# Reordering expert slots and splitting two more experts' hidden units in a routed-expert kernel

### Which function is being tuned?

```python
hid = relu(einsum('nd,edf->nef', h_flat, exp_w1) + exp_b1)      # 8 experts, 128 -> 512
eout = einsum('nef,efd->ned', hid, exp_w2) + exp_b2             # 512 -> 128
y = einsum('ned,ne->nd', eout, combine)                         # top 2 gates, others 0
x = x + y
# the adapter, then at the end:
out = stack([x0*ct + x1*st, -x0*st + x1*ct, x2*cp + x3*sp, -x2*sp + x3*cp])
```

### What was edited?

The first half's sixth expert moves ahead of the second half's first, and the first half's seventh behind the second half's fourth. Units 4 to 7 (experts 2 and 3 on the first half) take the three-part `output`; for them VectorE makes the high part with a copy, then the low part. The high and low parts of the second-layer weights of experts 2 and 3 are made ahead of the routing, expert 0 gets such parts as well, and others move. The rotation rows are computed after unit 22 in place of unit 14, and their spread is queued three gate loads further on. One memset moves from VectorE to GpSimd.

```diff
@@ -31,9 +31,9 @@
 TOK_EPS = 1e-08
 PI = 3.141592653589793
 FRONT = ((0, 2), (2, 4), (4, 8))
-SLOTS = ((0, 4, 0), (0, 4, 1), (0, 4, 2), (0, 4, 3), (0, 4, 4), (4, 8, 0), (4, 8, 1), (0, 4, 5), (4, 8, 2), (0, 4, 6),
-         (4, 8, 3), (0, 4, 7), (4, 8, 4), (4, 8, 5), (4, 6, 6), (4, 6, 7), (6, 8, 6), (6, 8, 7))
-SECOND = (1, 5, 2, 3, 6, 7, 4)
+SLOTS = ((0, 4, 0), (0, 4, 1), (0, 4, 2), (0, 4, 3), (0, 4, 4), (0, 4, 5), (4, 8, 0), (4, 8, 1), (4, 8, 2), (4, 8, 3),
+         (0, 4, 6), (0, 4, 7), (4, 8, 4), (4, 8, 5), (4, 6, 6), (4, 6, 7), (6, 8, 6), (6, 8, 7))
+SECOND = (2, 3, 0, 1, 4, 5, 6, 7)
 NS = len(SLOTS)
 FIRST_HALF_SLOTS = [s for s, (lo, hi, e) in enumerate(SLOTS) if lo == 0]
 SECOND_HALF_SLOTS = [s for s, (lo, hi, e) in enumerate(SLOTS) if lo > 0]
@@ -41,6 +41,7 @@
 LAST_OF_FIRST = FIRST_HALF_SLOTS[-1]
 LAST_SUMMED = 13
 LAST_ADDED = (NE - 2, NE - 3)
+CAST_UNITS = (4, 5, 6, 7)
 FIRST_SPLIT = 12
 LAST_SPLIT = 28
 NW = 6
@@ -103,12 +104,12 @@
 
 def split_unit(u):
 
-    return FIRST_SPLIT <= u < LAST_SPLIT
+    return u in CAST_UNITS or FIRST_SPLIT <= u < LAST_SPLIT
 
 
 def splits_until(u):
 
-    return min(max(u - FIRST_SPLIT + 1, 0), LAST_SPLIT - FIRST_SPLIT)
+    return sum(split_unit(v) for v in range(u + 1))
 
 
 def build(nc, x_feat, cols, ints, angles, w_l0, w_small, rows, w1, w2, consts, out):
@@ -342,6 +343,7 @@
         w1_lo = sem("w1_lo")
         w2_hi = sem("w2_hi")
         w2_lo = sem("w2_lo")
+        cast_ready = sem("cast_ready")
         hid_mm = sem("hid_mm")
         hid_f = sem("hid_f")
         hid_lo = sem("hid_lo")
@@ -447,7 +449,7 @@
             store_gates(1)
             for s in range(FIRST_OF_SECOND, NS):
                 load_gates(s)
-                if s == FIRST_OF_SECOND + 3:
+                if s == FIRST_OF_SECOND + 6:
                     spread_rotation()
 
             sp.wait_ge(res_ready[0], 1)
@@ -499,10 +501,13 @@
             inverse_root(n1, 4, 8)
             inverse_root(n2, 4, 8)
             add_out(0)
+            add_out(1)
             inverse_root(n3, 4, 8)
-            for s in range(1, 4):
-                add_out(s)
+            add_out(2)
+            add_out(3)
             pick_adapters()
+            pool.wait_ge(adapt_picked, NB)
+            V.memset(gT[A:A + 1, :], 1.0).then_inc(gT_one, 1)
             for s in range(4, LAST_SUMMED):
                 if s != LAST_OF_FIRST:
                     add_out(s)
@@ -594,7 +599,7 @@
                     else:
                         act.wait_ge(hid_used, USE_END[u - NHID])
                 ins = A_(chunk(hid, n), src, ACT.Relu, bias=b)
-                if split_unit(u):
+                if split_unit(u) and u not in CAST_UNITS:
                     if split_unit(u - NBUF):
                         act.wait_ge(hid_used, USE_END[u - NBUF])
                     ins = A_(chunk(hidh, n), src, ACT.Relu, bias=b)
@@ -634,6 +639,8 @@
                     first_high(2)
                     styled(1)
                     first_high(3)
+                    second_high(2)
+                    second_high(3)
                     gate_exp(0)
                 if u == 2:
                     first_high(4)
@@ -644,30 +651,28 @@
                 if u == 7:
                     first_sum(1)
                 if u == 8:
+                    first_high(5)
+                    second_high(0)
+                if u == 9:
                     styled(2)
                     second_high(1)
-                if u == 9:
-                    first_high(5)
                 if u == 10:
+                    second_high(4)
+                if u == 11:
                     gate_exp(1)
                     second_high(5)
-                if u == 11:
-                    second_high(2)
+                if u == 13:
                     turned_gates(1)
                     act.wait_ge(ang_set, 1)
                     A_(trig[:], ang[:], ACT.Sin).then_inc(trig_done, 1)
-                if u == 13:
-                    second_high(3)
-                if u == 14:
+                if u == 16:
+                    adapter_rows(0)
+                if u == 17:
                     first_high(6)
                     second_high(6)
-                if u == 16:
+                if u == 18:
                     first_high(7)
                     second_high(7)
-                    adapter_rows(0)
-                if u == 17:
-                    second_high(4)
-                if u == 18:
                     adapter_rows(1)
                 if u == 20:
                     bring_in(ACT.Gelu)
@@ -945,6 +950,9 @@
                 dve.wait_ge(hid_f, USE_END[u])
                 if split_unit(u - NBUF):
                     dve.wait_ge(hid_used, USE_END[u - NBUF])
+                if u in CAST_UNITS:
+                    V.tensor_copy(hidh[u % NBUF][:], hid[u % NHID]).then_inc(cast_ready, 1)
+                    dve.wait_ge(cast_ready, CAST_UNITS.index(u) + 1)
                 V.tensor_tensor(hidl[u % NBUF][:], hid[u % NHID], hidh[u % NBUF][:].bitcast(F32),
                                 ALU.subtract).then_inc(hid_lo, 1)
 
@@ -1044,6 +1052,8 @@
             V.tensor_tensor(adapt_w[0:A, :, A], adapt_w[0:A, :, A], ws("emb", A), ALU.add).then_inc(adapt_in, 1)
             first_low(2)
             split_styled(1)
+            second_low(2)
+            second_low(3)
             best_logits(0)
             combine(0)
             q2 = first_stats(2)
@@ -1052,45 +1062,49 @@
             second_rows(2, q2)
             q2 = second_stats(2)
             first_low(4)
+            split_hidden(4)
             dve.wait_ge(inv_ready, q2)
             V.scalar_tensor_tensor(nmr[:, gs[1]], n2.mv[:, gs[1], 0], -1.0, n2.inv[:, gs[1]],
                                    ALU.mult, ALU.mult).then_inc(nmr_ready, 1)
             gate_out(0)
+            split_hidden(5)
             gate_out(1)
+            split_hidden(6)
+            split_hidden(7)
             q2 = turned_stats(2)
+            first_low(5)
             style_factors(2, q2)
             gate_out(2)
+            second_low(0)
             split_styled(2)
+            gate_out(3)
             best_logits(1)
+            second_low(1)
             combine(1)
-            second_low(1)
-            first_low(5)
-            second_low(5)
-            gate_out(3)
             domains()
             centered_up()
             reduced_angles()
-            V.memset(gT[A:A + 1, :], 1.0).then_inc(gT_one, 1)
-            second_low(2)
+            split_hidden(12)
             gate_out(4)
             for u in range(FIRST_SPLIT, LAST_SPLIT):
-                split_hidden(u)
+                if u > FIRST_SPLIT:
+                    split_hidden(u)
                 if u % 2 == 1:
                     s = (u - 3) // 2
                     gate_out(s)
                     if s == LAST_OF_FIRST:
                         add_gated(s)
-                if u == 14:
+                if u == 22:
                     rotation_rows()
-                    second_low(3)
-                if u == 15:
+                if u == 17:
                     first_low(6)
+                    second_low(4)
+                if u == 18:
+                    second_low(5)
                     second_low(6)
-                if u == 17:
+                if u == 19:
                     first_low(7)
                     second_low(7)
-                if u == 19:
-                    second_low(4)
             dve.wait_ge(rot_done, 16)
             root = last_stats(0, 4, 1)
             gate_out(NS - 5)
@@ -1261,7 +1275,7 @@
                 else:
                     if n == 0:
                         pe.wait_ge(ld_first[1], 16)
-                    if s == 2 and c == 0:
+                    if s == 4 and c == 0:
                         pe.wait_ge(ld_rest[1], 16)
                     pe.wait_ge(hid_f, n + 1)
                     M(o, w2raw[:, e, cs], chunk(hid, n), start=first, stop=last).then_inc(hid_used, 1)
@@ -1346,9 +1360,9 @@
                     to_features(2)
                     pe.wait_ge(combT_ready, 1)
                     start_sum(1)
-                if n == 28:
+                if n == 30:
                     route(1)
-                if n == 31:
+                if n == 34:
                     pe.wait_ge(x2T_init, 2)
                     turn_gates(1)
                 if n == 38:
```

### What did one profiled run look like?

The page is one execution under the profiler, slowest core; times in us unless marked ns, Lnnn a source line. Parts: engine busy times, 40 slices in busy tenths (PEclk is TensorE's granted clock), DMA queues, the critical chain, the costliest instruction groups (busy, mean ns, idle before and its releaser), DMA issues.

```text
span 143.2 us, 2169 instructions
## 1 busy us (share of the span) xinstructions
PE 136.3 (95%) x662; PEld 104.0 (73%) x662; DVE 92.6 (65%) x313; ACT 97.1 (68%) x180; POOL 25.9 (18%) x38
## 2 busy tenths in 40 slices
PE   6999999999999999999999999999999999999950
PEld 6887736999888666466667877888888588997540
DVE  0197798885997026389867997492675624934673
ACT  3172999971919807857799999999988763555010
POOL 0001111210024105202375021020220002220210
PEclk9999999999999999999999999999999999999995
DMA  4799930000019600340755379934434203360011
GB/s 115 262 382 451 426 159 5 0 0 0 5 39 256 150 1 13 63 73 5 178 191 99 56 216 263 296 85 91 88 82 93 37 0 69 80 149 2 0 37 37
DMA packets 7419, 16.30 MB, mean 114 GB/s; under 512 B 1224, under 2 KB 2400, under 8 KB 7024
## 3 DMA queue, kind: packets, MB, share of 16 engines
q1 hardware_dynamic: 5104, 12.41, 26.3%
q0 software_dynamic: 1872, 3.41, 13.6%
q10 hardware_dynamic: 432, 0.35, 0.8%
HBM read 12.18 MB, written 0.57 MB: 89 GB/s over the span
## 4 chain that ended last, share of the span: by engine, by line
PE 78%; issue 9%; DVE 7%; POOL 3%; ACT 1%; DVEq 0%; POOLq 0%; ACTq 0%
PE bank L1267 12%; PE bank L1241 9%; PE bank L1245 8%; PE bank L1242 8%; PE bank L1130 6%; PE bank L1258 6%; PE bank L1260 5%; PE bank L1259 5%; PE bank L1184 3%; PE bank L1138 3%; POOL n_inv L472 2%; PE bank L1271 2%; PE bank L1279 2%; PE bank L1286 2%; PE bank L1222 1%
## 5 line engine op out<-in xcount | busy, mean ns | idle before, releaser
L596 ACT ACTIVATE w2m<-bank,wsm 128x512 f32<-128x512 f32 (+1 forms) x60 | 35.2, 610 | 10.4 <-PE bank L1245 9.5
L1241 PE MATMUL bank<-hsh,w1h 128*128 128x512 f32 (+1 forms) x80 | 35.1, 438 | 0.3 <-DVE hsh L855 0.3
L1245 PE MATMUL bank<-hsl,w1h 128*128 128x512 f32 (+1 forms) x80 | 28.0, 350 | 0.0
L1242 PE MATMUL bank<-hsh,w1l 128*128 128x512 f32 (+1 forms) x80 | 27.9, 348 | 0.0
L1267 PE MATMUL bank<-w2m,w2raw 128*128 128x256 f32 (+1 forms) x72 | 24.3, 451 | 0.0
L948 DVE TENSOR_TENSOR hidl<-w2m,hidh 128x1024 fp32r<-128x1024 f32 x12 | 14.7, 1223 | 14.3 <-ACT hidh L600 14.3
L600 ACT ACTIVATE hidh<-bank,wsm 128x512 fp32r<-128x512 f32 x32 | 22.2, 694 | 0.0
L472 POOL TENSOR_TENSOR n_inv<-n_v,expo 128x2 f32<-128x2 f32 (+1 forms) x12 | 10.1, 841 | 59.4 <-DVE n_v L779 59.4
L1241 PEld LDWEIGHTS bank<-hsh,w1h 128*128 128x128 f32 x80 | 15.0, 188 | 6.4 <-issue 3.7
L1242 PEld LDWEIGHTS bank<-hsh,w1l 128*128 128x128 f32 x80 | 15.1, 189 | 4.2 <-issue 2.4
L1245 PEld LDWEIGHTS bank<-hsl,w1h 128*128 128x128 f32 x80 | 15.0, 188 | 2.5 <-DVE hsl L857 0.4
(11 more groups left out here) (160 smaller groups left out, 208.9 us busy)
## 6 DMA issues: line engine op xcount, KB each, us to landing
xb<-gates_all SPq DMA_DIRECT2D x7, 256.0 KB, 3.6
cg<-gates_all SPq DMA_DIRECT2D x7, 256.0 KB, 4.2
branch<-z POOLq DMA_DIRECT2D x7, 256.0 KB, 4.4
w1raw<-w SPq DMA_DIRECT2D x1, 1536.0 KB, 11.0
w2raw<-w SPq DMA_DIRECT2D x1, 1536.0 KB, 14.0
branch<-x POOLq DMA_DIRECT2D x6, 256.0 KB, 4.2
rot<-rot_all SPq DMA_DIRECT2D x1, 1536.0 KB, 7.6
w1raw<-w SPq DMA_DIRECT2D x1, 512.0 KB, 6.9
```

The source lines that it names most:

```text
L596: ins = A_(chunk(hid, n), src, ACT.Relu, bias=b)
L1241: M(o, w1h[w][:, cs], high, start=True, stop=False)
L1242: M(o, w1l[w][:, cs], high, start=False, stop=False)
L1245: M(o, w1h[w][:, cs], low, start=False, stop=True).then_inc(hid_mm, 1)
```

### How fast was the old version?

| | |
|---|---|
| median of 3 runs | 144.74 us (144.38 to 144.75) |
| profiled execution: time, span | 145.04 us, 143.2 us |
| PE busy | 136.3 us (95%) |
| ACT, DVE busy | 97.1 us (68%), 92.6 us (65%) |
| POOL busy | 25.9 us (18%) |
| PE waits for DVE, all | 1.1 + 0.3 + 0.3 us |
| DVE subtraction to the low part, 128x1024 (L948) | 12 of them, mean 1,223 ns |
| accumulating DMA `branch<-z`, issue to landing | 4.4 us |

### What did the forecast say?

The prediction took TensorE to bound the kernel, busy 136.3 of 143.2 us. Its terms, 1.26 + 0.5 - 0.6, gave a gain of about 1.2 us, so 143.6 us, with a range of 142.5 to 145.6.

### Did it help?

Change in run time: +2.5%.

The changed kernel took 148.28 us (median of 6 runs, 147.43 to 149.11), the kernel before 144.75 us beside it. The ratio is 1.0248, with a 95% interval of 1.0219 to 1.0277.

The account below looks back on a forecast made before the run.

Parts of the forecast that it names:

- off the path: Rotation rows: their load, 7.6 us, falls near 104 to 112 us, still ahead of the last rows, if nothing collides.
- strongest way to the other side: First half's seventh expert: transfer meets rotation load, lands near 113 instead of 109, TensorE waits some 3 us, 146.6 us.
- the chance of a slower kernel, 0.21: Whole kernel: 0.21 for slower by over 0.3%, beside 0.63 faster by over 0.3% and 0.16 within 0.3%.
- its own two estimates: Rotation load near 104 to 112 us; first half's seventh expert gated two units later, at about 104 us.
- Products in three parts: Third and fourth expert, first half: 0.70 us each against 0.857 plain fp32; eight chunks save 1.26 us.
- The new wait for VectorE's splits: Third split, behind the second gate: ready at 51.5 us, wanted by TensorE at 50.9, a wait of 0.6 us.
- The term of the second half's wait: Second half starts four chunks later, so its wait for split rows goes: 0.31 us shown, about 0.5 with slow restart.
- VectorE's cast of 128x1024 fp32 values: VectorE's added splits: cast of 1024 columns about 0.75 us, subtraction 1.22, about 2 us a unit.

### Why was the prediction wrong?

**The main cause.** The first half's sum came late to TensorE, because two edits met. The new slot order gates the first half's seventh expert late, and the moved rotation rows put a load of 1.5 MB (with loads of expert gates queued right behind it) 0.6 us ahead of that expert's accumulating transfer, the DMA that adds its gated output to the running sum. The transfer took 8.0 us in place of 3.9, because its first packet moved only when the load was nearly through. TensorE stood idle for 3.3 us and then ran at half clock to about 120 us, which cost another 2.7 us in the profiled run. With the rotation put back alone the kernel took 142.41 us; with the late rotation kept and only the seventh expert gated earlier, 142.76 us; with the late rotation alone in the old kernel, 144.62 us against 144.40. Neither edit loses alone, and the pair turns a gain of 1.4% into a loss of 2.5%.

**The step that failed.** The prediction called the rotation rows off the path, "if nothing collides", and tested them only against their own consumer, the last rows. They do arrive in time for that. What they hurt was a neighbour on the DMA engines. With the rotation early, the same transfer landed 3.9 us after its issue, and its first packet moved 1.5 us after it. Behind the load it landed after 8.0 us and its first packet moved after 4.9, at 110.2 us, so 3.5 of the 4.1 us are a late start. The rotation rows also held VectorE and so put that transfer's issue off from 103.69 to 105.27 us. That alone would have cost no wait, by my estimate: 105.27 plus 3.9 us is 109.2, VectorE's gate of the last expert ended at 109.27, its addition of 0.7 us would have ended at about 110.0, and TensorE wanted the sum at about 110.9. So the whole wait is the stretch. The Trainium skill, page DMA: Bandwidth & Descriptors, section Rules for kernel authors, says that transfers issued from SyncE, ScalarE and GpSimd all run on the same 16 DMA engines and interleave. The trace bears out the common engines, both queues at work from 110 to 113 us with shares of 55.1% and 47.2% of them. It shows no interleaving ahead of that, and the measurement counts: from 105 to 110 us SyncE's queue moved 109 packets and GpSimd's none.

**The collision was named, but underpriced.** The prediction's strongest way to the other side was this very collision: landing near 113 us in place of 109, a wait of some 3 us, 146.6 us. The landing came at about 113.3 and the wait was 3.3 us, so its mechanism and the size of its wait were right; what it lacked was the clock, below. It got only the chance of a slower kernel, 0.21, although its own two estimates (rotation load from 104 to 112 us, the expert gated at about 104) already overlapped; an overlap found in one's own sum is the likeliest case and not a tail. The trace of the kernel before held the collision already. There the rotation load was issued at 82.42 us and GpSimd's transfer at 83.66. That transfer, and the packets from its issue to 88.8 us:

```profile
branch<-z POOLq DMA_DIRECT2D x1, 256.0 KB, 8.2
q1 hardware_dynamic: 116, 1.40, 95.1%
```

It took 8.2 us and moved no packet for the first 5, but nobody waited for it then, and the median of 4.4 us hides it.

**The term left out.** The half clock after the wait appeared nowhere. With the wait filled by 15 products whose result nobody reads, the sum was as late but the clock stayed at 1.00, the stretch behind took 3.13 us in place of 5.82, and the kernel lost 2.20 us against the kernel before, in place of 3.53. The Trainium skill, page TensorE: Matmul & The Clock Gate, section What's actually happening, says that the array's clock is gated to half, 1.2 GHz, according to how busy TensorE has lately been. The trace agrees: 0.50 was granted from 114 to 120 us, behind a wait of 3.3 us, and never in that stretch of the run with the filled wait.

**The gain was there, and larger than forecast.** Products in three parts started 0.69 us apart (48.98 to 49.67 us) where the plain fp32 ones took 0.857, as forecast. The new wait for VectorE's splits, forecast at 0.6 us, was 0.49: the last part of one product started at 50.13 us, so the next product would have followed at about 50.36, and it started at 50.85. The term of the second half's wait was too small. The changed kernel was 2.13 us ahead in the seventh slot (71.81 against 73.94 us), 1.65 without the 0.48 that it had at its start; that leaves 1.65 - 1.26 + 0.49, about 0.9 us, where 0.5 had been put. Most of it can be read from the kernel before:

```profile
55.47 1.02 PE L1267 MATMUL bank<-w2m,w2raw 128*128 128x512 f32 x2
57.02 1.02 PE L1267 MATMUL bank<-w2m,w2raw 128*128 128x512 f32 x2
59.32 1.02 PE L1267 MATMUL bank<-hid_more,w2raw 128*128 128x512 f32 x2
```

One step of `hidden` and a plain product took 1.55 us (55.47 to 57.02), the step with the wait 2.30 (57.02 to 59.32), so the wait with its slow restart cost 0.75 us. With the rotation back the whole came to 2.0 us (144.40 - 142.41), against 1.2 forecast.

**What stays open.** Why the transfer's packets stood until the load was nearly through is not shown. Three gate loads were queued close behind the rotation load: 256 KB at 104.99 us, and 128 KB at 105.47 and at 109.29. They moved no packet before 110 us, so it was not their data that filled the engines while the transfer stood; what they took from it later is, by my estimate, at most the other 0.6 us of the stretch. No run left them out.

### What carries over to other kernels?

When a change moves a large load that looks off the path, check it against every transfer in flight at its new time, and follow each of those to who waits for it. Look in the old trace at what such a transfer took right behind that load (here 8.2 us), not at its median (4.4). An accumulating transfer that ends in a wait of TensorE needs slack for a stretched flight. And a stall of TensorE can cost more than its length, here 3.3 us and then 2.7 us in the clock, in the profiled run: where a wait of 3 us can't be avoided, ask what the matmuls behind it cost at half clock.

### What did the runs show of the hardware?

- An accumulating transfer of 256 KB from GpSimd took 3.9 us without the rotation load. Issued 0.6 us behind SyncE's 1.5 MB load of 12 KB packets it took 8.0 us: no packet of it moved for 4.9 us, and the rest took 3.1. Transfers issued 0.65 us behind that load in two other kernels took 7.8 and 7.9 us, and one issued 1.24 us behind it 8.2.
- During its idle wait of 3.3 us TensorE's granted clock fell to 0.50, and it stayed there until about 120 us, although it was busy without a gap from 114.21 us; the stretch of 3.13 us at full clock then took 5.82 us. Products whose result nobody reads, put into the wait, kept the clock at 1.00.
- VectorE's cast of 128x1024 fp32 values to the high part took 0.68 us (0.75 expected from 0.43 for 512 columns), so a whole split took about 1.9 us.
